# The expert choice of a mixture layer: its prefix chain by TensorE and in PSUM, the weight remainders shared by two engines, and packed expert numbers

**Profiler page.** One profiled execution on the slowest core, in us unless ns is written; L12 is line 12 of the kernel. 1 busy time (PEld: TensorE's weight loads), 2 busy tenths in 40 slices (PEclk: granted clock), 3 DMA queues, 4 the chain that ended last, 5 costly groups with the idle time before them and its releaser, 6 DMA issues. The chain is left out here.

```text
span 2449.5 us, 41249 instructions
## 1 busy us (share of the span) xinstructions
PE 1949.0 (80%) x14289; PEld 1404.1 (57%) x14295; DVE 1652.8 (67%) x3661; ACT 1363.8 (56%) x3117; POOL 1026.3 (42%) x994
## 2 busy tenths in 40 slices
PE   6899999975869998278887788887998887984254
PEld 5344444445756665168765667676877776773122
DVE  6799999954755555654333676765666765659896
ACT  4388888853564554334452446474336565443897
POOL 1233233105543442445373664544545453423554
PEclk9699999997989998679997989898998988987587
DMA  4144444334300000435432000002000001010000
GB/s 112 22 55 51 49 56 50 39 130 177 93 10 1 1 2 1 158 91 155 118 99 110 1 1 2 1 2 97 1 1 1 1 2 39 1 46 16 0 1 35
DMA packets 48345, 111.68 MB, mean 46 GB/s; under 512 B 8976, under 2 KB 34320, under 8 KB 46608
## 3 DMA queue, kind: packets, MB, share of 16 engines
q0 software_dynamic: 17280, 41.27, 10.2%
q1 hardware_dynamic: 30864, 67.79, 8.1%
HBM read 63.35 MB, written 24.64 MB: 36 GB/s over the span
## 5 line engine op out<-in xcount | busy, mean ns | idle before, releaser
L3646 ACT ACTIVATE probs<-psum 128x512 f32<-128x512 f32 (+1 forms) x640 | 344.2, 601 | 100.5 <-PE psum L3570 85.9
L3688 DVE TENSOR_REDUCE max_parts<-psum 128x1 f32<-128x512 f32 x512 | 320.2, 684 | 34.1 <-PE psum L3508 28.3
L3570 PE MATMUL psum<-q_stack,k_stack 50*128 50x512 f32 (+1 forms) x640 | 240.7, 462 | 0.2 <-ACT probs L3646 0.2
L3508 PE MATMUL psum<-k_stack,q_stack 48*128 48x512 f32 x512 | 196.5, 472 | 12.9 <-ACT probs L3646 7.5
L3580 PE MATMUL psum<-probs,v_tok 128*17 128x256 f32 x2560 | 199.2, 393 | 0.2 <-ACT probs L3646 0.2
L3137 POOL TENSOR_TENSOR probs<-probs,row_sum 128x1024 f32<-128x1024 f32 x64 | 121.0, 1893 | 138.3 <-DVE row_sum L3156 138.3
L351 POOL TENSOR_TENSOR weights_rest<-L2f,weights_upper 128x256 fp32r<-128x256 f32 (+1 forms) x144 | 105.1, 757 | 153.7 <-ACT weights_upper L452 153.7
L3508 PEld LDWEIGHTS psum<-k_stack,q_stack 48*128 48x128 f32 x512 | 81.6, 193 | 127.6 <-DVE max_parts L3688 74.9
L3103 ACT ACTIVATE probs<-probs,row_least 128x256 f32<-128x256 f32 x256 | 126.9, 498 | 39.4 <-DVE row_least L3150 39.4
L3271 POOL DMA_DIRECT2D q_stack<-q_parts x56 | 30.5, 545 | 273.5 <-PE psum L3570 273.5
L2533 ACT ACTIVATE L1x<-psum,row_least 128x154 f32<-128x154 f32 x256 | 95.4, 399 | 76.6 <-DVE row_least L2591 76.6
(11 more groups left out here) (612 smaller groups left out, 6445.0 us busy)
## 6 DMA issues: line engine op xcount, KB each, us to landing
routed_y<-norm_turned SPq DMA_DIRECT2D x40, 256.0 KB, 2.3
k_stack<-k_parts POOLq DMA_DIRECT2D x56, 147.2 KB, 4.0
L1f<-in_L1f SPq DMA_DIRECT2D x1, 6912.0 KB, 22.4
L2f<-in_L2f SPq DMA_DIRECT2D x2, 2268.0 KB, 8.6
L1x<-in_L1x SPq DMA_DIRECT2D x1, 4226.0 KB, 14.3
k_stack<-k_parts POOLq DMA_DIRECT2D x56, 73.6 KB, 4.3
L0f<-in_L0f SPq DMA_DIRECT2D x1, 4096.0 KB, 12.5
L2a<-in_L2a SPq DMA_DIRECT2D x2, 2048.0 KB, 12.9
```

The lines of the kernel that those rows point to most:

```text
L3508: ins = pe.matmul(out, qs[s][r, a * P:(a + 1) * P].bitcast(F32R), ks[s][r, k * 512:(k + 1) * 512].bitcast(F32R), start=True, stop=True)
L3570: pe.matmul(net.ps[0:m, ST + n % NS, :], ks[s][r, k * P:k * P + m].bitcast(F32R), qs[s][r, :].bitcast(F32R), start=True, stop=True).then_i ...
L3646: act.activation(pb[0:m, n % NPB, (1 - e) * 512:(2 - e) * 512], net.ps[0:m, ST + (2 * n + e) % NS, :], ACT.Exp, scale=HD ** -0.5)\
L3688: ins = v.tensor_reduce(mx3[:, u % 2, a + 4 * e, k:k + 1], src, AX.X, ALU.max)
```

**Old kernel.**

| what | before |
|---|---|
| time, median of 3 runs | 2446.51 us (2436.92 to 2449.85) |
| the profiled execution | 2451.66 us, span 2449.5 us |
| mean granted TensorE clock | 0.889 of full speed |
| busy: PE, DVE, ACT, POOL | 80%, 67%, 56%, 42% |

**Computes.**

```python
def _gate(x, w_gate):
    T = x.shape[0]
    scores = jax.nn.sigmoid(x @ w_gate.T)
    sv = scores.reshape(T, G, E // G)
    group_scores = jax.lax.top_k(sv, 2)[0].sum(-1)
    top_groups = jax.lax.top_k(group_scores, TOPK_G)[1]
    allowed = jnp.zeros((T, G), dtype=bool).at[jnp.arange(T)[:, None], top_groups].set(True)
    masked = jnp.where(allowed[:, :, None], sv, -jnp.inf).reshape(T, E)
    _, idx = jax.lax.top_k(masked, TOPK)
    w = jnp.take_along_axis(scores, idx, axis=1)
    w = w / (w.sum(-1, keepdims=True) + 1e-06) * ROUTE_SCALE
    return (w, idx)

def _swiglu(x, w1, w3, w2):
    return jax.nn.silu(x @ w1.T) * (x @ w3.T) @ w2.T
```

**Patch.** The sums by expert land in 16 partitions of PSUM; three VectorE operations there round them to blocks, and two more TensorE matmuls with a triangular matrix turn them into starts (added straight into the places in PSUM) and ends. The ends become expert numbers by one comparison and one sum per partition, a matmul turns them into a row, and VectorE packs four into one integer. The values from the places to the row numbers lie in PSUM, save the places themselves and the two half-precision results. ScalarE copies the counts ahead of all the weights. The normalisation of the gate weights moves behind the last coded chunk. GpSimd makes the rests of 5 experts, VectorE those of the other 11 at the head of `run_blocks`, and TensorE waits for these before its first weights. TensorE loads one value for four blocks and takes it apart with shifts and masks.

```diff
@@ -863,6 +863,9 @@
             take_y(NB - 1)
 
 
+POOL_RESTS = 5
+
+
 class Choice:
 
 
@@ -872,11 +875,9 @@
         self.w = sb("weights", [P, T, E1])
         self.place = sb("place", [P, T, E1])
         self.top = sb("places_in_order", [P, T, 8])
-        self.end = sb("block_ends", [P, 2, 2 * E1])
+        self.expert = sb("experts_of_four_blocks", [P, SLOTS1 // 4], I32)
         self.slots = sb("routed_slots", [P, T * TOP], mybir.dt.uint32)
         self.tokens = sb("tokens", [P, SLOTS1], mybir.dt.uint32)
-        self.first4 = self.top[:, :, 0:TOP]
-        self.ends = self.end[:, 0, E1:2 * E1]
 
 
 def choose_experts(net, xT, rows, w, wg, rank_row, unit, unit_upper, chosen, rows_x, rows_stored):
@@ -885,7 +886,6 @@
     GR = 4
     CH = 16
     CHUNKS = T * TOP // CH
-    UNITS = list(range(E1))
     with ExitStack() as ctx:
         sb = lambda name, shape, dt=F32: net.sb(ctx, name, shape, dt)
         sem = lambda name: net.sem(ctx, f"choose_{name}")
@@ -897,21 +897,27 @@
         every, ones = sb("chosen_bf16", [P, T, E1], BF16), sb("ones_bf16", [P, 1], BF16)
         tri, tri_t = sb("tri_bf16", [P, P], BF16), sb("tri_tiles_bf16", [P, 2, T * E1], BF16)
         same, counts = sb("same_bf16", [P, 2, E1], BF16), sb("counts_bf16", [P, 2, P], BF16)
-        need = sb("blocks_needed", [P, E1])
+        after, expert = sb("block_after", [P, E1]), sb("block_expert", [P, 1])
+        single, double = sb("expert_row", [1, SLOTS1]), sb("expert_pairs", [1, SLOTS1 // 2])
+        need, starts = sb("blocks_needed", [E1, P], BF16), sb("start_tiles", [E1, T, E1], BF16)
         count = sb("count_f16", [P, P, CH], F16)
         token = sb("token_f16", [P, T, TOP], F16)
-        ratio = sb("place_ratio", [P, T, TOP])
         block_of, row_of = sb("block_of", [P, T * TOP], F16), sb("row_of", [P, T * TOP], F16)
         at_row = sb("at_row", [P, 2, P, CH], F16)
         coded = sb("coded_block", [P, 2, SLOTS1, CH], F16)
         logits_done, scT_ready, sc_turned, consts_ready, tables_ready, every_ready = (
             sem(n) for n in ("logits", "scT", "sc_turned", "consts", "tables", "every"))
-        counted, counts_ready, placed, row_ready, coded_ready, consumed, tokens_made = (
-            sem(n) for n in ("counted", "counts", "placed", "row", "coded", "consumed", "tokens"))
+        counted, counts_ready, placed, coded_ready, consumed, expert_found, expert_turned, totals_made, need_ready = (
+            sem(n) for n in ("counted", "counts", "placed", "coded", "consumed", "expert_found", "expert_turned",
+                             "totals", "need"))
         unit_copied, vec = sem("unit_copied"), sem("vec")
         block = ctx.enter_context(nc.Block())
         ps = net.ps
-        LOGITS, SCORES, PLACES, COUNTS, TOKENS = 0, 1, 2, 3, 4
+        LOGITS, SCORES, PLACES, COUNTS, TOKENS, CHAIN, ORDER = 0, 1, 2, 3, 4, 5, 6
+        chain = ps[:, CHAIN, :]
+        few, ratio = chain[0:E1, 0:2], chain[:, P:P + T * TOP].rearrange("p (t k) -> p t k", k=TOP)
+        order = ps[:, ORDER, 0:T * 8].rearrange("p (t k) -> p t k", k=8)
+        first4 = order[:, :, 0:TOP]
 
         @block.sync
         def _(sp):
@@ -934,12 +940,19 @@
             pe.matmul(ps[:, PLACES, 0:T * E1], tri[:], flat, start=True, stop=False, skip_group_check=True)
             pe.wait_ge(counts_ready, 1)
             for h in range(2):
-                pe.matmul(ps[:, COUNTS, E1:2 * E1], counts[:, h], same[:, h], start=h == 0, stop=h == 1,
+                ins = pe.matmul(ps[0:E1, COUNTS, 2:3], same[:, h], counts[:, h, 0:1], start=h == 0, stop=h == 1,
+                                skip_group_check=True)
+            ins.then_inc(totals_made, 1)
+            for h in range(2):
+                pe.matmul(ps[:, PLACES, 0:T * E1], counts[:, h], tri_t[:, h], start=False, stop=False,
                           skip_group_check=True)
-            for h in range(2):
-                ins = pe.matmul(ps[:, PLACES, 0:T * E1], counts[:, h], tri_t[:, h], start=False, stop=h == 1,
-                                skip_group_check=True)
-            ins.then_inc(placed, 1)
+            pe.wait_ge(need_ready, 1)
+            pe.matmul(ps[:, PLACES, 0:T * E1], need[:], starts[:], start=False, stop=True, skip_group_check=True)
+            pe.matmul(ps[:, COUNTS, E1:2 * E1], need[:], tri[0:E1, 1:E1 + 1], start=True, stop=True,
+                      skip_group_check=True).then_inc(placed, 1)
+            pe.wait_ge(expert_found, 1)
+            pe.matmul(ps[0:1, COUNTS, P:P + SLOTS1], expert[:], net.ident[:, 0:SLOTS1], start=True, stop=True,
+                      skip_group_check=True).then_inc(expert_turned, 1)
             for q in range(CHUNKS):
                 pe.wait_ge(coded_ready, q + 1)
                 for i in range(CH):
@@ -956,22 +969,22 @@
             act.wait_ge(w.first, 16)
             act.copy(tri[:], w("tri"))
             act.copy(tri_t[:], w("tri_t"))
+            act.activation(starts[:], w("tri")[0:E1, 0:E1].unsqueeze(1).broadcast_to([E1, T, E1]), ACT.Copy,
+                           scale=float(P))
             act.copy(same[:], w("same")).then_inc(consts_ready, 1)
             act.wait_ge(logits_done, 1)
             act.activation(scT[:], ps[:, LOGITS, :], ACT.Sigmoid).then_inc(scT_ready, 1)
             act.copy(count[:], spread(w("count"), CH))
             act.copy(token[:], spread(w("token"), TOP)).then_inc(tables_ready, 1)
-            act.wait_ge(w.landed, 16)
-            for n in UNITS[0:6]:
-                unit_up(n)
             act.wait_ge(counted, 1)
             act.copy(counts[:], spread(ps[:, COUNTS, 0:2], P)).then_inc(counts_ready, 1)
-            for n in UNITS[6:]:
+            act.wait_ge(w.landed, 16)
+            for n in range(E1):
                 unit_up(n)
 
         @block.gpsimd
         def _(pool):
-            for n in UNITS:
+            for n in range(POOL_RESTS):
                 pool.wait_ge(unit_copied, n + 1)
                 rest(pool, unit[:, n, :], unit[:, n, :], unit_upper[:, n, :])
 
@@ -1013,7 +1026,6 @@
                 return top[:, :, 3:4].broadcast_to([P, T, E1])
 
             step(v.memset(ones[:], 1.0))
-            step(v.memset(chosen.end[:], 0.0))
             v.wait_ge(sc_turned, 1)
             do(v.tensor_copy(sc[:], by_token(ps[:, SCORES, :])[:, :, 0:E1]))
             sv = sc[:].rearrange("p t (g k) -> p (t g) k", k=E1 // GR)
@@ -1043,31 +1055,25 @@
             step.settle()
             do(v.tensor_tensor(chosen.w[:], sc[:], chosen.mask[:], ALU.mult))
             do(v.tensor_reduce(tot[:], chosen.w[:], AX.X, ALU.add))
-            do(v.tensor_scalar(tot[:], tot[:], 1e-6, None, ALU.add))
-            do(v.reciprocal(tot[:], tot[:]))
-            do(v.tensor_tensor(chosen.w[:], chosen.w[:], spread(tot[:], E1), ALU.mult))
-
+
+            v.wait_ge(totals_made, 1)
+            do(v.tensor_scalar(few[:, 0:1], ps[0:E1, COUNTS, 2:3], 1.0 / P, (P - 1) / (2.0 * P), ALU.mult, ALU.add))
+            do(v.tensor_scalar(few[:, 1:2], few[:, 0:1], 8388608.0, None, ALU.add))
+            v.tensor_scalar(need[:], few[:, 1:2].broadcast_to([E1, P]), -8388608.0, None, ALU.add)                .then_inc(need_ready, 1)
             v.wait_ge(placed, 1)
-            do(v.tensor_scalar(need[:], ps[:, COUNTS, E1:2 * E1], 1.0 / P, (P - 1) / (2.0 * P), ALU.mult, ALU.add))
-            do(v.tensor_scalar(need[:], need[:], 8388608.0, None, ALU.add))
-            do(v.tensor_scalar(need[:], need[:], -8388608.0, None, ALU.add))
-            last = lambda a, back=0: a[:, E1 - back:2 * E1 - back]
-            do(v.tensor_copy(last(chosen.end[:, 0, :]), need[:]))
-            for n, back in enumerate((1, 2, 4, 8)):
-                a, b = chosen.end[:, n % 2, :], chosen.end[:, (n + 1) % 2, :]
-                do(v.tensor_tensor(last(b), last(a), last(a, back), ALU.add))
-            do(v.tensor_tensor(need[:], chosen.ends, need[:], ALU.subtract))
-            do(v.scalar_tensor_tensor(chosen.place[:], need[:].unsqueeze(1).broadcast_to([P, T, E1]), float(P),
-                                      ps[:, PLACES, 0:T * E1].rearrange("p (t e) -> p t e", e=E1), ALU.mult, ALU.add))
-            do(v.tensor_tensor(chosen.place[:], chosen.place[:], chosen.mask[:], ALU.mult))
+            step(v.tensor_scalar(after[:], ps[:, COUNTS, E1:2 * E1], w("token")[:, 0:1], None, ALU.is_le))
+            do(v.tensor_tensor(chosen.place[:], ps[:, PLACES, 0:T * E1].rearrange("p (t e) -> p t e", e=E1),
+                               chosen.mask[:], ALU.mult))
+            do(v.tensor_reduce(expert[:], after[:], AX.X, ALU.add))
+            v.tensor_scalar(expert[:], expert[:], E1 - 1.0, None, ALU.min).then_inc(expert_found, 1)
             for t in range(T):
-                step(v.max(chosen.top[:, t, :], chosen.place[:, t, :]))
+                step(v.max(order[:, t, :], chosen.place[:, t, :]))
             step.settle()
-            do(v.tensor_scalar(ratio[:], chosen.first4, 1.0 / P, -(P - 1) / (2.0 * P), ALU.mult, ALU.add))
```

(40 more changed lines are left out.)

**Outcome.** The kernel now needs 1.3% less time.

| what | before | after |
|---|---|---|
| time, median | 2445.7 us (2436.92 to 2449.85, 4 runs) | 2410.2 us (2404.96 to 2414.09, 4 runs) |
| ratio after / before, 95% interval | | 0.9865 (0.9838 to 0.9892) |
| span of the profiled execution | 2449.5 us | 2412.3 us |
| mean granted TensorE clock | 0.889 | 0.890 |
| busy PE, DVE, ACT, POOL | 80, 67, 56, 42% | 81, 68, 57, 42% |

The change makes the kernel faster by 1.35% (1.1 to 1.6%): 33 us, with 26 to 40 us as the interval.

The account below looks back on a forecast made before the run. Bound by a serial chain of mostly tiny VectorE operations up to the first gather, then by TensorE's instruction stream. 20 us from the chain, minus 3 for rests, plus 4 for loads: 21 us, so 2425 us, range 2413 to 2438.

Parts of the forecast that it names:

- the register loads: TensorE's loads of expert numbers: 60 of 80 go, shifts and masks come; 4 us of 10.5 us idle for issue gained.
- the way to no gain: Eight shifts and masks per packed value cost 8 us over loads saved, rests and gathers block 6 us: 2440 us; no own chance.
- The chain: VectorE's serial operations up to the first gather: first coded block begins near 1018 instead of 1037.29, gaining 19 to 20 us.
- nothing behind it is longer: Behind the start of the first coded block, no work takes longer than before, so the 19 to 20 us stay gained.
- the copy of the counts at 1008.6: Counts copied at about 1008.6 instead of 1013.98, behind six weight copies: 5 us gained.
- 3 us to the places: Between counts and places, the chain in PSUM needs about 3 us, against 13 us before.
- 7 us more: Behind the places, expert number, maxima, ratios and codes take some 7 us, two of them still at the slow 1.7 us.
- the place in PSUM: Beside GpSimd's rests, VectorE operations between SBUF tensors take 1.75 us each, one that reads PSUM 0.42 us.
- The rests on VectorE: 11 rests, about 0.9 us each, during the first rows' gathering slow gathers and may hold up the first product: 3 us lost.

**Why the prediction was wrong.**

The forecast was faster, 2425 us in a range of 2413 to 2438; the kernel took 2410.2 us, below the range. The direction was right.

**The main cause.** Two savings make up the gain. One is that GpSimd works beside VectorE's chain for 10 us instead of 28: the chain from the mask to the token numbers fell from 45.1 to 24.2 us, and handing 11 of the 16 weight rests to VectorE, with the old chain left as it was, took it to 30.2 us. The other is the packed expert numbers: the 40 pairs of blocks fell from 141.3 to 129.3 us, at the same granted clock of 0.98, and with the packing alone undone they took 140.5 us and the kernel 11.7 us more.

**The step that failed: the register loads.** The prediction took 4 us for them; they gave 12. It read the 10.5 us of idle time "<- issue" ahead of the first product of a pair and credited less than half of it; the only reason that it names is that shifts and masks come in. Three things were wrong.
- The shifts and masks cost hardly anything. The 140 register operations they add take 36 ns each in the sequencer (5 us in all, spread over 125 us), and they are seven for each packed value, 0.25 us together, where the way to no gain reckoned eight, dearer by 0.4 us than the three loads saved. The products that they lie among show no clear cost: the start-to-start times of the first twelve products of each pair, from the second on, sum to 49.7 us with the shifts and masks, to 49.3 in the kernel before and to 48.8 with the packing undone.
- The idle row did not hold all of the cost. Another 4.8 us stood under "<- DVE x_rest", and went to nothing in the changed kernel and came back as 4.3 us when only the packing was undone. Idle time is also counted from the modelled end of a matmul, 0.28 us after its start, while the next could start 0.12 us after it. Measured from start to start around the loads, TensorE spent 26.9 us there before, of which 40 x 0.12 = 4.8 us were its own pace: 22.1 us were lost, not 10.5. Of the changed kernel's 12.0 us, 7.2 are lost. The trace of the kernel before held nearly that number already: its weight loads waited 23.7 us "<- issue" ahead of these products, and 8.1 us in the changed kernel.
- The price is not one per load. Two loads with their checks hold TensorE's sequencer for 1.29 us, and the products queued ahead cover 0.7 of them. With one load of two numbers per pair (0.69 us) the pairs took 131.0 us, 10.3 of the 12 us saved with the same number of places where something is loaded. The 20 loads of four numbers gave the last 1.7 us: each place where something is loaded, one value or two, also delays the second product behind it by 0.1 us (2 us for the 20 places that were gone). Why it does so was not tried.

The 14.8 us fewer at the loads and the 2 us at the second products became 12 on the clock. In the same stretch the product that waits for VectorE came 3.9 us later in sum (its idle time rose from 1.6 to 5.3 us), and the other products took 0.9 us more.

**The chain: the size came out nearly right, in part by luck.** 19 to 20 us were forecast and 20.9 measured. But the prediction reckoned with the first code near 10 us after the mask and with "nothing behind it is longer". The first code started 6.1 us after the mask, while GpSimd was still at work, and its three operations took 6.9 us instead of the 2.7 that they take alone. The two misses cancel. The forecast's own terms also give less than the 20 us of its sum: the copy of the counts at 1008.6, 3 us to the places and 7 us more put the first code at 1018.6, a gain of 18.7 us. It read 13 us from the counts to the places where the kernel before took 14 (1014.34 to 1028.27), and reckoned 7 us from the places to the first code, where the changed kernel took 3.1. As an earlier first code only meets GpSimd at work, the place in PSUM, on which the prediction leaned, is worth little: with the chain's tiles back in SBUF the first code started 5.1 us later and the token numbers came 0.9 us later. And the 5 us for the earlier copy of the counts did not come from it alone: that part alone moved the token numbers by 0.6 us. With GpSimd left to make all 16 rests, the whole new chain gained 5.2 us. Of the 20.9 us, then, about 15 belong to the sharing and 0.9 to PSUM. The 5.1 us between the sharing alone (30.2) and the new chain in SBUF (25.1) belong to the earlier counts, the running sum by TensorE and the normalisation moved out of the chain; these were not tried apart.

**The rests on VectorE.** 3 us of loss were forecast. The rests cost 2.6 us against the kernel that leaves them all to GpSimd (14.1 against 11.5 us from the token numbers to the first product), but against the kernel before the stretch grew only 1.3 us, since the expert numbers are no longer worked out there (with the sharing alone, where they still were, it grew from 12.8 to 16.1 us). Gathers took 1.40 to 1.44 us beside the rests and 0.95 us behind them, as foreseen.

**What stays open.** These parts sum to 31.6 us, 10.6 more than the forecast's 21: 8 from the loads, 1.7 from the rests and 0.9 from the chain. They agree with the timed 33 us (26 to 40). The two profiled executions differ by 5.6 us more, 2.8 of it ahead of the mask and 2.8 behind the pairs. The mask stood between 997.8 and 1007.6 us in eight profiles, with nearly the same work ahead of it, so these runs show no effect of the change there. Why the single loads of four numbers take longer than those of two (566 against 324 ns) is open too.

**The rival.** The strongest way to no gain was that register arithmetic costs more than the loads save and that rests and gathers block each other for 6 us. The first is refuted by the 12 us; the second came to 2.6 us.

**What to carry to other kernels.**

When tiny VectorE operations take 1.7 us each, look for GpSimd work beside them and shorten that before reshaping the chain; a chain that merely starts earlier under it gains almost nothing, because the wait moves into the next operations. Count register loads in a matmul stream by the time that the sequencer is held, against the time of the matmuls queued ahead: one load may cost little where two do not, and several small numbers fit in one. Measure idle time around such points from start to start, read the waits of the weight loads beside those of the matmuls, and distrust the releaser named for them when the sequencer was busy.

**What the runs showed of the hardware.**

- GpSimd and VectorE slow each other both ways, by operation: VectorE's half-precision `at_row`, with two SBUF inputs, took 2.82 us instead of 1.22, GpSimd's rest 2.31 us instead of 1.78. VectorE's MAX8 over SBUF took 1.32 us for its 16 in either case, and operations that read PSUM kept 0.15 to 0.42 us.
- Gathers issued by GpSimd took 1.40 to 1.44 us instead of 0.95 while VectorE subtracted SBUF tensors. By the Trainium skill ("SBUF — State Buffer", section "Who interferes with whom") a `tensor_tensor` takes only the read side of the shared ports and is inferred to leave the writing of descriptors free; the measured 0.45 us decides for this kernel.
- A register load for TensorE took 298 ns at the median when two stood together, 324 ns when one stood ahead of every pair and 566 ns when one stood at every second pair. Why the last is longer was not tried.
- Two such loads with their address arithmetic and checks held TensorE's sequencer for 1.29 us, one for 0.69 us, and the product after the next started 0.22 us behind it instead of 0.12.
